# Running counts opened with run beginnings, run rows carried in the node rows, counts split into bytes on ScalarE

**Profiler page.** How to read it: one execution, slowest core, us unless ns; L and a number is a source line. 1 busy time by engine, 2 the same in 40 slices (tenths; PEclk the granted TensorE clock), 3 DMA queues, 4 the chain that set the end, 5 groups by cost and what they waited for, 6 DMA issues and landing times. The chain is left out here.

```text
span 9053.5 us, 75897 instructions
## 1 busy us (share of the span) xinstructions
PE 2109.9 (23%) x10266; PEld 1189.0 (13%) x10266; DVE 6287.1 (69%) x29390; ACT 2678.8 (30%) x8010; POOL 6718.9 (74%) x6679
## 2 busy tenths in 40 slices
PE   7599978650000000000555530000000000000000
PEld 4255544330000000000233310000000000000000
DVE  9799989760784444443899978989877888852222
ACT  0011111110230022221677755555433555520000
POOL 7777777777767777777777746777777777777777
PEclk9899999985555555555555555555555555555555
DMA  6122221222431122222222224333212333310000
GB/s 152 48 63 49 47 44 20 54 63 56 107 102 51 53 75 73 71 71 59 79 88 90 89 95 104 88 85 87 67 53 57 87 86 85 86 52 22 22 22 21
DMA packets 1017171, 616.22 MB, mean 68 GB/s; under 512 B 799467, under 2 KB 914986, under 8 KB 1015734
## 3 DMA queue, kind: packets, MB, share of 16 engines
q1 hardware_dynamic: 542150, 318.28, 13.0%
q0 software_dynamic: 213312, 215.45, 10.0%
q10 hardware_dynamic: 261296, 78.75, 3.6%
HBM read 344.22 MB, written 273.55 MB: 68 GB/s over the span
## 5 line engine op out<-in xcount | busy, mean ns | idle before, releaser
L1405 POOL DMA_INDIRECT work<-table,end_idx x3136 | 3083.5, 983 | 1166.4 <-issue 878.3
L1059 DVE SCALAR_TENSOR_TENSOR bank<-bank,same_run,work 128x64 f32<-128x64 f32 x3920 | 1126.8, 287 | 1406.8 <-DMA work<-table,end_idx 1406.2
L314 ACT ACTIVATE work<-work 128x64 f32<-128x64 f32 x5098 | 1730.3, 426 | 412.4 <-DVE work L305 411.4
L1077 PE MATMUL bank<-work,follows 128*128 128x64 f32 x20 | 6.9, 448 | 5193.6 <-DVE work L1073 5193.6
L1063 DVE SCALAR_TENSOR_TENSOR bank<-work,first_run,bank 128x64 f32<-128x64 f32 x3920 | 1097.9, 280 | 0.1
L1679 POOL DMA_INDIRECT acc<-nodes,work x784 | 789.9, 1007 | 255.8 <-issue 223.4
L682 POOL DMA_INDIRECT acc<-node_tab,acc x784 | 771.7, 984 | 257.9 <-issue 257.9
L300 ACT ACTIVATE work<-work 128x7 f32<-128x7 f32 (+2 forms) x563 | 118.8, 211 | 2795.0 <-DVE work L290 2394.4
L273 DVE BATCH_NORM_STATS2 work<-work 128x6 f32<-128x64 f32 x5098 | 689.6, 212 | 164.4 <-DMA work<-s_rec 140.1
L1077 PEld LDWEIGHTS bank<-work,follows 128*128 128x128 f32 x20 | 5.0, 311 | 5195.3 <-DVE work L1073 5195.3
L707 ACT ACTIVATE work<-bank 128x392 f16<-128x392 f32 x392 | 173.6, 494 | 1192.7 <-PE bank L755 1148.2
(11 more groups left out here) (218 smaller groups left out, 7186.4 us busy)
## 6 DMA issues: line engine op xcount, KB each, us to landing
table<-work SPq DMA_DIRECT2D x392, 224.0 KB, 2.0
work<-table,end_idx POOLq DMA_INDIRECT x3136
nodes<-zeros ACTq DMA_DIRECT2D x8, 3136.0 KB, 35.9
work<-lowrow SPq DMA_DIRECT2D x196, 128.0 KB, 3.0
work<-in_x SPq DMA_DIRECT2D x56, 448.0 KB, 3.3
nodes<-work ACTq DMA_DIRECT2D x56, 448.0 KB, 3.6
work<-nodes SPq DMA_DIRECT2D x56, 448.0 KB, 4.6
nodes_out<-work SPq DMA_DIRECT2D x56, 448.0 KB, 2.8
```

Source lines behind the costliest of these rows:

```text
L314: ins = nc.scalar.activation(to[:, j, :], rows[:, j, :], func, scale=self.r[:, j:j + 1], bias=self.b[:, j:j + 1])
L1059: nc.vector.scalar_tensor_tensor(self.at(t), self.at(t - 1), same_run[:, self.a, t:t + 1], rows[:, k, :], ALU.mult, ALU.add).then_inc(self ...
L1405: nc.gpsimd.indirect_dma_start(got[b][:, k, :], None, source, bass.IndirectOffsetOnAxis(ap=end_idx[:, a, t:t + 1], axis=0)).then_inc(got_i ...
```

**Old kernel.**

- median of 3 runs: 9031.03 us (9029.54 to 9032.16)
- the profiled execution's own time: 9055.22 us
- its span in the profile: 9053.5 us
- GpSimd (POOL) busy: 6718.9 us, 74%
- VectorE (DVE) busy: 6287.1 us, 69%
- ScalarE (ACT) busy: 2678.8 us, 30%
- TensorE (PE) busy: 2109.9 us, 23%
- mean granted TensorE clock: 0.598 of full speed

**Computes.**

```python
edge_index = jnp.stack([src, dst])
h = relu(layernorm(x));  x = x + L0(edge_index, h)      # 3 hops: segment_sum over row = src, gathers col = dst
h = relu(layernorm(x));  x = x + L1(h, edge_attr, ...)  # MLP messages, segment_sum over dst
h = relu(layernorm(x));  x = x + L2(h, edge_index)      # 3 hops, segment_sum over dst
h = relu(layernorm(x));  x = x + L3(edge_index, h)      # 3 hops, segment_sum over dst
```

**Patch.** The counts in PSUM no longer start at zero: an identity matmul first loads each node's run beginning (`base_col`), so the place read back is the final one and nothing is looked up for it. The row of a dst run is copied by two strided transfers from `node_tab` into the node rows, which grow from 128 to 132 floats; the MLP layer finds it in the rows that it gathers. Only the 392 lookups by dst are left. The float32 counts are split into a high and a low byte on ScalarE (four activations a group in place of two, and VectorE's subtraction is gone). The src records start before group 14 of dst (`FROM = 1`). The first dst hop's loads of `state` are spread over the hop.

```diff
+HW = C + 2
+NW = 2 * HW
-        nodes = dram("nodes", [NP, 2 * C])
+        nodes = dram("nodes", [NP, NW])
...
-                    z = nodes.rearrange("(p j c) (h d) -> j h p c d", p=P, c=ZC, h=2)
+                    z = nodes.rearrange("(p j c) w -> j p c w", p=P, c=ZC)
                     for k in range(NC // ZC):
-                        act.dma_start(z[k, 1], zeros[:].unsqueeze(1).to_broadcast([P, ZC, C])).then_inc(s_clear, 16)
+                        act.dma_start(z[k][:, :, 0:HW], zeros[:].unsqueeze(1).to_broadcast([P, ZC, HW])).then_inc(s_clear, 16)
...
+                    c.do(nc.vector.tensor_copy(base_col, base))
...
-            FROM = NTR - NG // TG + 1
+            FROM, UPTO = 1, 1 + NG // TG
...
                     for t in range(T):
-                        for a in range(2):
-                            nc.gpsimd.indirect_dma_start(
-                                looked[:, a, t, :], None, node_tab,
-                                bass.IndirectOffsetOnAxis(ap=node_idx[:, a, t:t + 1], axis=0)).then_inc(got_in.sem, 16)
+                        nc.gpsimd.indirect_dma_start(
+                            looked[:, t, :], None, node_tab,
+                            bass.IndirectOffsetOnAxis(ap=node_idx[:, 1, t:t + 1], axis=0)).then_inc(got_in.sem, 16)
...
                     def split(a, i, b, g):
 
-                        act.wait_ge(s_sum[a], g + 1)
+                        act.wait_ge(s_sum[a], g + 2)
                         if reused(i, b, 1):
                             act.wait_ge(s_x[a], g * GR)
+                            act.wait_ge(s_big[a], g)
+                        halve(a, (b + 1) % 2, g * 2 + 4)
+
+                    def halve(a, c, n):
                         for h in range(2):
-                            ins = nc.scalar.activation(big[(b + 1) % 2][:, h, :], bank[2 * a + h][:, 0:NHI], ACT.Copy)
-                        ins.then_inc(s_big[a], 1)
+                            nc.scalar.activation(whole[c][:, h, :], bank[2 * a + h][:, 0:NHI], ACT.Copy).then_inc(s_rest[a], 1)
+                        act.wait_ge(s_rest[a], n)
+                        nc.scalar.activation(big[c], parts[c][:, :, :, 1], ACT.Copy, scale=256.0)
+                        nc.scalar.activation(rest[c], parts[c][:, :, :, 0], ACT.Copy).then_inc(s_big[a], 1)
...
+                    reps = node_tab.rearrange("(p h c) f -> h p c f", p=P, h=2)
+                    rows = nodes.rearrange("(c h p) w -> h p c w", p=P, h=2)
+                    for h in range(2):
+                        act.dma_start(rows[h][:, :, HW + C:NW], reps[h][:, :, 2:4]).then_inc(s_rep, 16)
+                    first_split(1)
                     each(1, 0, split)
-                    with act.Fori(1, FROM) as i:
-                        each(1, i, split)
                     act.wait_ge(s_ready, 1)
                     act.wait_ge(s_xst, 16)
                     both(FROM)
-                    with act.Fori(FROM + 1, NTR) as i:
+                    with act.Fori(FROM + 1, UPTO) as i:
                         both(i)
-                    for b in range(TG):
-                        record(NTR, b)
+                    with act.Fori(UPTO, NTR) as i:
+                        each(1, i, split)
+                    act.wait_ge(s_rep, 32)
...
+                    def bases(a):
+                        for h in range(2):
+                            ins = nc.tensor.matmul(bank[2 * a + h][:, 0:NHI], ident[:], base_col[:, a, h * NHI:(h + 1) * NHI],
+                                                   start=True, stop=True)
+                        ins.then_inc(s_sum[a], 1)
...
-                    def remain(a, i, b, g):
-
-                        dve.wait_ge(s_big[a], g + 1)
-                        for h in range(2):
-                            ins = nc.vector.tensor_tensor(rest[(b + 1) % 2][:, h, :], bank[2 * a + h][:, 0:NHI],
-                                                          big[(b + 1) % 2][:, h, :], ALU.subtract)
-                        ins.then_inc(s_rest[a], 1)
...
-                        remain(a, i, b, g)
...
-                        c.do(nc.vector.tensor_tensor(put, looked[:, a, :, 2 * a], rank[:, a, :], ALU.add))
+                        c.do(nc.vector.tensor_copy(put, rank[:, a, :]))
...
-                    if begin and a:
-                        for n in range(NT):
-                            cols = slice(n * T // NT, (n + 1) * T // NT)
-                            if n:
-                                sp.wait_ge(s_state, n * 16)
-                            sp.dma_start(acc[:, cols, :], by_partition(state)[:, cols, :]).then_inc(s_state, 16)
...
+                    if begin and a:
+                        load_state(0)
                     for g in range(NG):
...
+                        if begin and a and b == 0 and i < NT - 1:
+                            load_state(i + 1)
...
-                        nc.vector.scalar_tensor_tensor(got[b], pair[b][:, :, C:2 * C], 0.25, got[b], ALU.mult, ALU.add
+                        nc.vector.scalar_tensor_tensor(got[b], pair[b][:, :, 0:C], 0.25, got[b], ALU.mult, ALU.add
                                                        ).then_inc(s_whole, 1)
+                        nc.vector.tensor_copy(end_idx[:, 1, g * G:(g + 1) * G], pair[b][:, 0:G, NW - 1]).then_inc(s_end, 1)
```

More of the change, by code:

```diff
@@ L19 @@
 I32 = mybir.dt.int32
+U16 = mybir.dt.uint16
+U8 = mybir.dt.uint8
 ALU = mybir.AluOpType
@@ L182, in program @@
         ones_row = sb("ones_row", [1, P])
-        zeros = sb("zeros", [P, C])
+        zeros = sb("zeros", [P, HW])
         res_col = sb("res_col", [P, 1])
@@ L230, in program @@
         s_put = lend(T, dt=I32)
-        looked = lend(2, T, 4)
+        looked = lend(T, 4)
+        base_col = lend(2, NC)
         s_meta = lend(T, RW)
@@ L351, in _ @@
                     for t in table:
-                        sp.dma_start(t[ZROW:ZROW + P, :], zeros[:]).then_inc(s_clear, 16)
+                        sp.dma_start(t[ZROW:ZROW + P, :], zeros[:, 0:C]).then_inc(s_clear, 16)
                     sp.wait_ge(s_conv, 3)
@@ L555, in _ @@
                     assert c.n == 30, c.n
+                    c.do(nc.vector.tensor_copy(base_col, base))
+                    c.wait()
                 @block.tensor
@@ L588, in ranks @@
             x_in = ph.landed("r_x", 16 * (T - XT))
-            got_in = ph.landed("r_got", 16 * 2 * T)
+            got_in = ph.landed("r_got", 16 * T)
             s_xst = ph.sem("r_xst")
@@ L597, in ranks @@
             junk = [take(NHI) for _ in range(GR)]
+            whole = [take(NHI).bitcast(U16).rearrange("p (h c) -> p h c", h=2) for _ in range(2)]
+            parts = [w.bitcast(U8).rearrange("p h (c b) -> p h c b", b=2) for w in whole]
             w1, w2 = take(P, parts=2 * CE), take(P)
@@ L609, in ranks @@
             s_at, s_fst = ([ph.sem(f"e_{n}{b}") for b in range(2)] for n in ("at", "fst"))
-            s_asm, s_ready, s_rc = (ph.sem("d_" + n) for n in ("asm", "ready", "rc"))
+            s_asm, s_ready, s_rc, s_rep = (ph.sem("d_" + n) for n in ("asm", "ready", "rc", "rep"))
             s_xr = [ph.sem(f"d_xr{b}") for b in range(G)]
             put_s = [ph.landed(f"d_puts{b}", 16 * G * (NG // G)) for b in range(G)]
-            FROM = NTR - NG // TG + 1
+            FROM, UPTO = 1, 1 + NG // TG
             NBAT = NGR // 2
@@ L701, in split, with first_split @@
                     def split(a, i, b, g):
-                        act.wait_ge(s_sum[a], g + 1)
+                        act.wait_ge(s_sum[a], g + 2)
                         if reused(i, b, 1):
                             act.wait_ge(s_x[a], g * GR)
+                            act.wait_ge(s_big[a], g)
+                        halve(a, (b + 1) % 2, g * 2 + 4)
+                    def halve(a, c, n):
                         for h in range(2):
-                            ins = nc.scalar.activation(big[(b + 1) % 2][:, h, :], bank[2 * a + h][:, 0:NHI], ACT.Copy)
-                        ins.then_inc(s_big[a], 1)
+                            nc.scalar.activation(whole[c][:, h, :], bank[2 * a + h][:, 0:NHI], ACT.Copy).then_inc(s_rest[a], 1)
+                        act.wait_ge(s_rest[a], n)
+                        nc.scalar.activation(big[c], parts[c][:, :, :, 1], ACT.Copy, scale=256.0)
+                        nc.scalar.activation(rest[c], parts[c][:, :, :, 0], ACT.Copy).then_inc(s_big[a], 1)
+                    def first_split(a):
+                        act.wait_ge(s_sum[a], 1)
+                        if a:
+                            act.wait_ge(s_x[0], T)
+                            act.wait_ge(s_big[0], NGR + 1)
+                        halve(a, 0, 2)
                     def biased(m):
@@ L714, in biased @@
                         nc.scalar.activation(zb, bank[2][:, 0:GR * P], ACT.Identity, bias=b1).then_inc(s_zb, 1)
+                    first_split(0)
                     for g in range(NGR):
@@ L749, in group @@
                         pe.wait_ge(s_build[a], g + 1)
```

(81 more changed lines are left out.)

5 lines of the change are left out of this document (1 added, 4 removed).

**Outcome.** Run time went down by 2.9%.

The changed kernel takes 8776.67 us (median of 4 runs, 8751.47 to 8780.57), beside 9030.28 us for the kernel before in the same comparison: ratio 0.9714, 95% interval 0.9696 to 0.9733, so 254 us less. The profiled executions differ by a little more, 9053.5 us against 8778.8 us of span, because the one of before lay some 25 us above its median.

The account below looks back on a forecast made before the run. The rank stage was taken as bound by VectorE's groups and by GpSimd's lookups, then record scatters. From 9031 us, minus 320 (stage), plus 190 (transfers), minus 40 (state loads) gave 8861 us; predicted 8860 us, range 8735 to 9010.

Parts of the forecast that it names:

- main mechanism: Rank stage: with 392 lookups left, record scatters start near 1215 us and the stage ends near 1855 us, 320 us gained.
- the two transfers of 8-byte pieces: Between the rank stage's passes: 100,352 pieces issued by ScalarE keep it from opening the dst counts, costing 190 us.
- The step on VectorE: Src pass: two subtractions removed, 0.8 of 1.1 us a group counted before TensorE limits; pass ends near 1105 us.
- The scatter's pace and the tail: Rank stage: dst groups held to the scatter's pace up to the 70th; the last 28 need about 190 us more.
- The loads at the first dst hop: First dst hop: spreading the state loads gives back about 40 of the 49.5 us that VectorE waits.
- The wider rows: Node rows and the MLP layer's gathers: wider rows and gathers should cost nearly nothing.
- The strongest case against: Pass boundary: 8-byte pieces at three times the clearing's price block ScalarE's queue over 400 us; about 9080 us; slower 0.09.

**Why the prediction was right, and which term was off.**

The prediction was 8860 us in a range of 8735 to 9010 us; the kernel takes 8776.67 us, a ratio of 0.9714 to the kernel before. The direction and the main mechanism held. The gain was 254 us where 170 us were forecast, and most of that difference lies in one term, the price of the two transfers of 8-byte pieces.

**The main cause.** The rank stage used to end with 392 scatters of src records (514 us from first to last issue), which had to wait for 784 lookups on the same engine, until 1663 us. With 392 lookups less and the records opened before group 14 of the dst groups, they start at 1334 us, and the stage ends 222 us earlier (2194 against 1972 us), of the 275 us between the two profiles. Both halves are needed. With only the opening put back to group 56, the kernel took 8932 us and the stage ended 148 us later; with only the lookups put back, it took 9096 us, above the kernel before, since the record buffers filled and held ScalarE, TensorE and VectorE for 300 us. How much either is worth depends on the other, so these costs do not add up to the gain.

**The step on VectorE, right in kind and too large.** The prediction counted 0.8 us of the 1.1 us a group saved in the src pass, because TensorE stood close behind VectorE, and put that pass's end at 1105 us. It ended near 1133 us: 49 us gained in place of 77. The row beside the forecast could have told: the pass starts at 458 us and TensorE was busy 658 us in it, so with TensorE's work unchanged it could not end before 1116 us. In the changed kernel TensorE was busy 656 of 667 us of the pass and VectorE waited 51 us for it; with two equal subtractions a group put back on VectorE the pass ended at 1178.5 us. Over the whole kernel that work, 218 us of VectorE, cost 65 us. The coincidence of 218 us of removed vector work with 222 us gained in the stage would have misled a reader who looked at busy time alone.

**The scatter's pace and the tail, right.** The prediction said that the dst groups would be held to the scatter's pace up to the 70th and that about 125 us would follow the last scatter (1730 to 1855 us). Measured are 112 us, from 1860 to 1972 us. The last 28 groups now close the stage, but they still hang on GpSimd, whose scatters free the record buffers: with the scatters ending at 2182 us (lookups put back) or 1780 us (transfers moved) the stage's end followed 107 and 114 us behind them. The way up to the scatter was a little too short. The first 14 dst groups were put at 105 us; with the transfers moved away they took 122 us, one wait of 26.9 us for a low row among them, and the scatter took 526 us in place of 514. Without the transfers the stage ended 301 us earlier than in the kernel before, where 320 us had been forecast.

**The term that was mis-sized: the transfers of 8-byte pieces.** The prediction charged 190 us for the time in which ScalarE's queue is held between the passes. With both transfers moved into a later hop the stage ended 78.6 us earlier and the kernel took 8689 us, a ratio of 0.961 to the kernel before (95 us better, by the ratios). So 190 us were charged for what cost about 80. First, the queue was counted as held for all pieces. It was held 78.8 us, until the second transfer was taken in, and that one drained behind the engine's back: the first landed after 84.2 us, the second after 161.0 us. Second, the pieces were feared to be half as dear again as those of the clearing of the node rows. They were about a fifth dearer: 161 us for 100,352 pieces of 8 bytes, some 136 us for as many pieces of 256 bytes, from the first issue of the clearing to its last landing. Third, a held queue was named as the only price. Of the 80 us about 46 are TensorE's shorter pause, and about 31 are VectorE's later waits for low rows, which the pieces delayed on the DMA engines; no run separated the two. With 80 in place of 190 us the sum would have given 8751 us.

**The loads at the first dst hop, right.** Forecast was 40 of the 49.5 us that VectorE waits for its first node chunk. The wait fell to 3.9 us and returned to 50.0 us when the loads were put back at the hop's start, which cost 35 us by the ratios and 27 us in the profile.

**The wider rows.** "Cost nearly nothing" held for the time: the 784 MLP gathers took 1027.7 us from first to last start, as before (1027.6 us). It did not hold for the clearing and the stores of the rows, which took twice as long each, as the last section shows.

The strongest case against, 400 us of held queue, did not come true: a piece of 8 bytes took 1.2 times as long as one of 256 bytes, not three times.

The Trainium skill says, in "Trainium Kernel Development and Optimization", section Key Constraints, that DMAs issued from the SP, ACT and POOL queues run on the same 16 DMA engines and interleave. The trace agrees: with the small pieces on ScalarE's queue VectorE waited 80.4 us for low-row loads that SyncE's own queue had issued, and 26.9 us with the pieces elsewhere.

What stays open: the third src hop, which fills the node rows, came out 14 us shorter. GpSimd's 392 scatters there took a mean of 1048 ns in place of 1090 ns; no run separated the cause.

**What to carry to other kernels.**

Before counting what a removed operation saves, find the chain whose end closes the stage. Here 218 us of VectorE work were worth 65 us, while 392 lookups on an engine that then stood idle for 188 us carried the gain, together with the earlier start that they allowed. When work is removed ahead of a bounded ring of buffers, move the consumer's start as well, or the ring stalls the producers. And put a transfer of many tiny pieces into a stage whose issuing engine has no work: the same 160 us of DMA cost about 80 us between two passes, by a held queue and by late loads of other queues, and nothing in a hop.

**What the runs showed of the hardware.**

**Pieces of 8 bytes took only about a fifth longer than pieces of 256 bytes.** From DRAM to DRAM, at 16-byte and 528-byte strides, 100,352 of them took 161.0 us. Spread over 16 engines, an estimate, that is 161.0 x 16 / 100,352 = 26 ns a piece on one engine. The clearing in the kernel before, 100,352 pieces of 256 bytes from SBUF to every 512 bytes, was issued from 15.7 us on, and its last transfer, issued at 115.6 us, landed about 36 us later: some 136 us, or 22 ns a piece. Other transfers ran beside both.

**The second of two large transfers held its queue about as long as the first took.** Of the two of 50,176 pieces the first held ScalarE's queue for 0.69 us and landed after 84.2 us; the second held it for 79.6 us and landed after 161.0 us.

**Rows of 264 bytes at a stride of 528 took twice the time of rows of 256 bytes at a stride of 512.** The clearing transfers held ScalarE's queue a median of 32.1 us each in place of 16.45 us, with the same number of pieces and 3% more bytes. The same shows where only the address moved: 448 KB stores of 256-byte rows into the node rows took 7.3 us from issue to landing in place of 3.6 us, as the pages' lists of DMA issues show, first that of the kernel before, then that of the changed one.

```profile
nodes<-zeros ACTq DMA_DIRECT2D x8, 3136.0 KB, 35.9
...
nodes<-work ACTq DMA_DIRECT2D x56, 448.0 KB, 3.6
```

```profile
nodes<-zeros ACTq DMA_DIRECT2D x8, 3234.0 KB
...
nodes<-work ACTq DMA_DIRECT2D x56, 448.0 KB, 7.3
```

In neither place did it reach the time: the clearing ends long before its rows are used, and the stores lie beside a hop bound by GpSimd. The Trainium skill, "DMA: Bandwidth & Descriptors", section How a descriptor splits into AXI transactions, says that a transaction must start at a 256-byte-aligned address, so that for a piece which does not start there the first transaction starts at the boundary below it, and the bytes before the piece still cost beats of 32 bytes. Counted by that rule over the starts that a stride of 528 bytes gives, a piece of 256 or 264 bytes takes about 12 beats in place of 8, an estimate of 1.5 times, and nearly always two transactions in place of one. The trace agrees in direction; the factor measured is 2, and the measurement decides.

**TensorE's granted clock fell at the pass boundary and came back.** In the 65 us without a matmul (1140 to 1205 us) the granted clock was 0.50, which is 1.2 GHz, then 0.69, 0.87 and 0.91 in the following stretches (columns as for the src groups above).

```profile
1140.00:1205.00 65.00, 0.00 (x0) 0.00 (x0) 4.40 (x21) 0.00 (x0) 5.06 (x6) 0.50 1.43 83
1205.00:1215.00 10.00, 7.69 (x34) 3.81 (x34) 3.52 (x18) 4.98 (x8) 0.00 (x0) 0.69 1.07 6
1215.00:1260.00 45.00, 24.66 (x136) 13.44 (x136) 20.62 (x94) 9.95 (x16) 0.00 (x0) 0.87 1.28 17
1260.00:1333.00 73.00, 61.87 (x340) 33.68 (x340) 60.12 (x271) 25.01 (x41) 0.00 (x0) 0.91 0.36 24
```

With the transfers moved away it was 0.82 from 1140 to 1205 us and 1.00 from 1205 to 1253 us. How much of the 80 us the lower clock is, no run separated.

**What splitting counts into bytes took on ScalarE.** The split of one group is four activations: two of 392 float32 values from PSUM to 16-bit integers, 495 ns each, and two from strided bytes to float16, 857 and 840 ns. That is 2.7 us a group, where a src group took 6.9 us.
